# A selective-scan kernel: the last two inflow products of each unit made one operation of 1024 columns

### Which function is being tuned?

```python
dA = jnp.exp(delta[..., None] * A)
dBx = delta[..., None] * Bm[:, :, None, :] * x[..., None]
def step(h, inputs):
    dA_t, dBx_t, C_t = inputs
    h = dA_t * h + dBx_t
    y_t = jnp.einsum('bdn,bn->bd', h, C_t)
    return (h, y_t)
...
x = x + 0.5 * _L0_ffn_ref(_layernorm(x, axis=-1), ...)
x = x + _L0_attn_ref(_layernorm(x, axis=-1), ...)
x = x + 0.5 * _L0_ffn_ref(_layernorm(x, axis=-1), ...)
```

### Which lines change?

The first and the second inflow stay as they are. The third and the fourth become one operation of 1024 columns in the place of the third: SPREAD is read twice (a broadcast), the third inflow goes into the INFLOW bank, the fourth is written over SPREAD itself. For that the two banks change places (6 and 7), so that the pair is contiguous. The fourth scan reads its inflow from SPREAD, and the next unit's `spread` waits for the fourth scan instead of the fourth inflow. The allowance in `room` grows by 16, so the router's pieces may be cut at other places.

```diff
+LAST_PAIR = 2
...
-    return 147 * n + 95 * own - 650 - LENGTH_ON_DVE.get(m, 0)
+    return 147 * n + 95 * own - 634 - LENGTH_ON_DVE.get(m, 0)
...
-        Y_FFN, Y_MIX, SPREAD, INFLOW = bank[:, 4, :], 5, bank[:, 6, :], bank[:, 7, :]
+        Y_FFN, Y_MIX, SPREAD, INFLOW = bank[:, 4, :], 5, bank[:, 7, :], bank[:, 6, :]
...
                 if u:
-                    pe.wait_ge(s_dbx, WAYS * u)
+                    pe.wait_ge(s_scan, WAYS * u)
...
-                dve.tensor_tensor(INFLOW, SPREAD, rep[n % 2][WAYS + c], ALU.mult).then_inc(s_dbx, 1)
+                if c < LAST_PAIR:
+                    dve.tensor_tensor(INFLOW, SPREAD, rep[n % 2][WAYS + c], ALU.mult).then_inc(s_dbx, 1)
+                else:
+                    pair = rep_dx[n % 2][:, c * BLK:(c + 2) * BLK].rearrange("p (c t) -> p c t", c=2)
+                    dve.tensor_tensor(bank[:, 6:8, :], SPREAD.unsqueeze(1).broadcast_to([P, 2, BLK]), pair, ALU.mult)\
+                        .then_inc(s_dbx, 2)
...
-                dve.wait_ge(s_dbx, WAYS * u + c + 1)
+                dve.wait_ge(s_dbx, WAYS * u + (c + 1 if c < LAST_PAIR else WAYS))
...
-                dve.tensor_tensor_scan(state[WAYS * (u % U_RING) + c], decay[WAYS * (u % D_RING) + c], INFLOW,
+                dve.tensor_tensor_scan(state[WAYS * (u % U_RING) + c], decay[WAYS * (u % D_RING) + c],
+                                       INFLOW if c < WAYS - 1 else SPREAD,
...
-                    dbx(m, LATE_SCANS[s])
+                    if LATE_SCANS[s] == LAST_PAIR:
+                        dbx(m, LAST_PAIR)
                     scan(m, LATE_SCANS[s])
```

### What did one profiled run look like?

How to read it: one execution, slowest core, us unless ns; L and a number is a source line. 1 busy time by engine, 2 the same in 40 slices (tenths; PEclk the granted TensorE clock), 3 DMA queues, 4 the chain that set the end, 5 groups by cost and what they waited for, 6 DMA issues and landing times. The chain is left out here.

```text
span 1988.7 us, 25159 instructions
## 1 busy us (share of the span) xinstructions
PE 1918.3 (96%) x7920; PEld 818.3 (41%) x7920; DVE 1662.0 (84%) x2557; ACT 1240.5 (62%) x1865; POOL 1627.4 (82%) x1622
## 2 busy tenths in 40 slices
PE   9999999999999999999999999999999999999999
PEld 4443443444334443443434434444344334334444
DVE  5737889899998999998999899998998988988533
ACT  5436767667666676675666666677666666565322
POOL 3646999988898899977989899789888897889455
PEclk9999999999999999999999999999999999999999
DMA  6002002100020002000200020002100020010000
GB/s 247 1 1 74 22 22 59 42 19 26 24 73 22 17 27 80 22 22 22 74 27 22 22 74 22 27 27 62 35 20 24 27 75 27 16 29 15 1 6 6
DMA packets 30278, 72.59 MB, mean 37 GB/s; under 512 B 4672, under 2 KB 5440, under 8 KB 27712
## 3 DMA queue, kind: packets, MB, share of 16 engines
q1 hardware_dynamic: 30144, 70.98, 11.1%
HBM read 62.58 MB, written 8.39 MB: 36 GB/s over the span
## 5 line engine op out<-in xcount | busy, mean ns | idle before, releaser
L1099 POOL TENSOR_TENSOR hid<-hid,rw 128x512 f32<-128x512 f32 x704 | 890.8, 1278 | 177.2 <-DVE hid L955 116.1
L795 ACT ACTIVATE silu_g<-bank 128x512 f32<-128x512 f32 x736 | 426.4, 596 | 612.3 <-PE bank L498 604.8
L498 PE MATMUL bank<-hid,wd 128*128 128x512 f32 x1472 | 759.0, 600 | 3.2 <-POOL hid L1099 2.8
L1110 POOL TENSOR_TENSOR arena<-arena 128x512 f32<-128x512 f32 x512 | 651.6, 1273 | 106.4 <-DVE arena L984 46.5
L955 DVE SCALAR_TENSOR_TENSOR hid<-bank,silu_g 128x512 f32<-128x512 f32 x736 | 488.9, 681 | 247.4 <-PE bank L498 140.8
L498 PE MATMUL bank<-xh,wu_high 128*128 128x512 f16 x1440 | 431.3, 381 | 37.3 <-DVE hid L955 34.5
L498 PE MATMUL bank<-xh,wg_high 128*128 128x512 f16 x1472 | 441.0, 381 | 18.1 <-ACT silu_g L795 15.7
L974 DVE TENSOR_TENSOR bank<-bank,arena 128x512 f32<-128x512 f32 x512 | 355.3, 694 | 32.4 <-PE bank L498 25.6
L984 DVE TENSOR_TENSOR_SCAN arena<-arena,carry,bank 128x512 f32<-128x512 f32 x256 | 327.7, 1280 | 9.0
L498 PEld LDWEIGHTS bank<-hid,wd 128*128 128x128 f32 x1472 | 272.6, 191 | 149.7 <-issue 50.2
L787 ACT ACTIVATE arena<-arena,a_neg 128x512 f32<-128x512 f32 x512 | 327.3, 710 | 1.5 <-DVE arena L984 0.2
(11 more groups left out here) (110 smaller groups left out, 837.1 us busy)
## 6 DMA issues: line engine op xcount, KB each, us to landing
arena<-bc_rows SPq DMA_DIRECT2D x128, 256.0 KB, 3.6
arena<-delta_rows SPq DMA_DIRECT2D x8, 1024.0 KB, 5.7
arena<-dx_rows SPq DMA_DIRECT2D x8, 1024.0 KB, 7.5
arena<-weights_in SPq DMA_DIRECT2D x11, 512.0 KB, 10.9
wd<-wd_in SPq DMA_DIRECT2D x2, 1472.0 KB, 12.8
delta_rows<-m_sq SPq DMA_DIRECT2D x32, 64.0 KB, 1.7
dx_rows<-m_cent SPq DMA_DIRECT2D x32, 64.0 KB, 1.7
bc_rows<-bc_sb SPq DMA_DIRECT2D x8, 256.0 KB, 2.0
```

The source lines that it names most:

```text
L498: return pe.matmul(dst, lhsT, rhs, start=start, stop=stop)
L795: act.activation(silu_g[to, t % S_RING * BLK:(t % S_RING + 1) * BLK], bank[of, at(("g", t)), :], ACT.Silu, scale=1.0 / WS).then_inc(s_silu, 1)
L1099: pool.tensor_tensor(h, h, rw[:, j % 2 * BLK:(j % 2 + 1) * BLK], ALU.mult).then_inc(s_hid, 1)
L1110: pool.tensor_tensor(s, s, c_row[u % C_RING], ALU.mult).then_inc(s_term, 1)
```

### What were the times without the change?

| what | value |
|---|---|
| time, median of three | 1989.13 us |
| profiled execution, its own time | 1990.47 us |
| span of its trace | 1988.7 us |
| TensorE (PE) busy | 1918.3 us, 96% |
| VectorE (DVE) busy | 1662.0 us, 84% |
| GpSimd (POOL) busy | 1627.4 us, 82% |
| PE waits for `prod` on DVE (hid L955) | 36.3 us in 40 waits |
| DVE idle before `prod`, ended by PE or by the silu on ACT | 140.8 and 97.4 us |
| a DVE multiplication of 512 columns (L852) | 676 ns |
| a DVE multiplication of 256 columns (L871, by denom) | 450 ns |
| stretch 170 to 600 us: PE busy, DVE busy | 415.55 and 388.49 of 430 us |

### What happened to the run time?

Change in run time: -0.36%.

With the change the kernel takes 1980.99 us (median of 6 runs, 1977.64 to 1985.01); the kernel before, beside it on the same chip, 1988.6 us (6 runs, 1986.8 to 1990.44). The ratio is 0.9964, with a 95% interval of 0.9949 to 0.998: 7.6 us faster. The prediction was 1994 us, slower.

What follows compares the result with a forecast made beforehand. The prediction took TensorE, busy for 96% of the span, to bound the kernel. About 13 us lost and 9 gained made it 4 to 5 us slower, 1994 us, with a range of 1978 to 2006.

Steps and rivals of the forecast that it cites:

- the later release counted as a loss on top: At the next unit's spread: release about 1.05 us later, some 20 units losing 0.5 to 0.8 us each, 10 to 16 us.
- the way to the other side: TensorE's stand at the spread only replaces one at the next up products; about 1981 us; chance of faster 0.34.
- more slow products after longer stands: On TensorE behind the spread: a few slow products after longer stands, counted within the 10 to 16 us lost.
- the saved time: On VectorE, the pair at 1.2 us saves about 0.17 us in a unit, 22 us over 128.
- VectorE's saved time worth 8 to 10 us: Some 40 stretches where TensorE waits for VectorE, mainly at up products, each give back about a quarter of a microsecond.
- the pieces of the router's chain: In the router: its pieces move a little with the larger allowance, which may go either way; no size given.

### Why was the prediction wrong?

The forecast was 4 to 5 us slower (1994 us); measured were 7.6 us faster (ratio 0.9964, 0.9949 to 0.998).

**The main cause.** VectorE gets through its part of each unit 0.200 us sooner (4.785 against 4.984 us from the multiplication of slot 1 to the end of the fourth scan), and where VectorE is behind, TensorE waits that much less: at one spread 1.38 us, against 1.58 with the later release alone. (The spread is TensorE's product that lays a unit's rows of B over the partitions.) With the change's order and release kept, and VectorE's stretch lengthened by a short extra operation to 5.072 us, the kernel took 1.0006 times the kernel before (0.9998 to 1.0015): the gain is gone, at the same mean granted clock as the change's (0.9976 and 0.9975). At 5.271 us it took 1.0088 times. A part of the gain, estimated below, comes by way of a higher granted clock.

**The step that failed: the later release counted as a loss on top.** The forecast was that the next unit's spread, which now waits for the fourth scan, comes about 1.05 us later and costs some 20 units 0.5 to 0.8 us each, 10 to 16 us in all. The delay was right: at the spread between units 15 and 16 TensorE stood 1.38 us instead of 0.33. The loss was not. In those units VectorE is the one that is late, and it does not wait for that spread: it has a multiplication left behind the fourth scan, and TensorE, held up at the spread, only arrives later at the up product, where it would have stood for VectorE anyway. The units of four slots got 6.1 us longer, those of five slots 11.7 us shorter. The release alone, moved in the kernel before, gave 0.9995 (0.9986 to 1.0004), no net loss: TensorE's waits at the spread grew by 12.6 us and those for VectorE's gate multiplication fell by 10.1, while VectorE's own waits for the spread stayed at 25.1 us against 25.6. The prediction named this as the way to the other side, at 1981 us, and took it for the less likely; it added two waits of one late engine as though they lay behind each other. It also expected more slow products after longer stands, where the granted clock came out higher (below).

**A term that was mis-sized: the saved time.** The forecast put the saving at 0.17 us, all of it in the pair being one operation (about 1.2 us for 1388 ns; it took 1223). Its own 0.9 ns a column would have made the pair 1.15 us and the saving 0.23; from 694 and 1223 ns a further column costs 1.03 ns. The saving is 0.200 us, and only 0.064 of it is the pair. With the third and fourth inflows made one behind the other as two operations, the stretch is 4.848 us and the kernel takes 0.9962 times the kernel before (0.995 to 0.9974), as fast as the change within the intervals. The other 0.136 us is a hand-over that went: a scan that waits for the inflow just ahead starts 0.03 us behind its end, one whose inflow was made earlier starts 0.09 us ahead of the end of the operation in front; and inflows side by side overlap by 0.10 us. What the merging itself gives the kernel's time is too little for these runs to show.

The Trainium skill, "VectorE: DVE Perf Modes", section "The DRAIN you can't avoid", reports eight copies that took the same time with a semaphore after each as with one after the last, so that the semaphore costs nothing extra there; its section "Rules for kernel authors" says to minimize the count of operations and not the semaphores. For this chain the trace differs from that rule: the same count of operations, in an order with one wait on the operation just ahead fewer, took 0.136 us less in each unit, and one operation fewer 0.064. The same page of the Trainium skill, section "The TRN2 errata — SBUF-src ops pay a fixed extra latency per instruction", gives a float32 `tensor_tensor` addition (N + 151) cycles at 0.96 GHz, which for the multiplications here makes an estimate of 691 and 1224 ns for 512 and 1024 columns; the trace agrees (694 and 1223 ns).

**What was right, and what only looks so.** The forecast had VectorE's saved time worth 8 to 10 us, at the up products. Its size was near: from the later release alone (0.9995) to the change (0.9964) it is about 6 us. Its place was not: the waits at the up products did fall from 34.5 to 22.9 us, but with the later release alone, which saves VectorE nothing, they fell to 24.3 as well. The saved time shows at the spread, where TensorE's products wait 11.8 us against 15.2 with the release alone. That the pieces of the router's chain, which the larger allowance may cut at other places, would move the time little either way was right: with the allowance of before the rest of the change gave 0.9962 (0.995 to 0.9975).

**The clock's part.** The granted clock of TensorE is at 1.2 GHz instead of 2.4 for a few us after some long stands. Over a run it came to 0.9947 on average in 15 runs of the kernel before and 0.9975 in the six of the change. One place is the unit of five slots near 1700 us: before, TensorE stands 2.10 us at an up product, and a pair of gate products behind takes 1.06 us where another takes 0.59.

```profile
1704.74 0.60 PE L498 MATMUL bank<-xh,wu_high 128*128 128x512 f16 x2 [2.10 <-DVE hid L955]
...
1706.63 1.06 PE L498 MATMUL bank<-xh,wg_high 128*128 128x512 f16 x2
...
1710.10 0.59 PE L498 MATMUL bank<-xh,wg_high 128*128 128x512 f16 x2
```

The unit, from 1696.2 to 1712.3 us before, takes 16.10 us at a granted clock of 0.89; after, from 1692.5 to 1705.8 us, 13.30 us at 1.00, where the stand is split in two of about 1 us.

How much of the gain comes this way can be estimated from the single executions. Among the 15 of the kernel before, a straight line gives 1.8 us less for each 0.001 of granted clock; among the six of the change, 1.9 us. By that, 0.9975 against 0.9947 is worth about 5 of the 7.6 us, an estimate, as the two sets did not run side by side. Side by side on one chip, at a granted clock of 0.996 (to three places), the kernel before took 1987.7 to 1989.5 us (four executions), the later release alone 1990.3 and 1990.8, the change with the allowance of before 1987.1, and the change with the pair as two operations 1985.9 and 1986.0. So at an equal clock the later release costs about 2 us and VectorE's shorter stretch, in the new order, brings 3 to 5, estimates from these few executions. The release alone ran at 0.9966 on average, by the same line some 3 us better than 0.9947, which gives those 2 us back. The higher clock by itself is not the cause: the release alone ran at 0.9966 and the change with the short extra operation at 0.9976, and neither was faster than the kernel before. Why the later release goes with a higher clock was not separated by a run; the split stand above is one instance.

### What carries over to other kernels?

Where one engine is late, the waits for it do not add up: a release that comes later, in front of a stand which would have followed anyway, mostly moves that stand, so follow the late engine's own chain from wait to wait and ask whether that gets shorter. On an engine that runs a chain of short operations, look at the hand-overs before merging: an operation that waits for the one just ahead of it starts after its end, an independent one before it, and putting independent work between the two can be worth more than one operation fewer.

### What did the hardware show that was not expected?

A scan whose two inputs both lie in SBUF took 1641 ns in the median, up to 2324, where the same scan with its inflow in PSUM takes 1220 ns in every unit. The shortest took 1209 ns, so writing over its own inflow does not make a scan slow by itself. In the same run GpSimd's product of the hidden rows rose from 1278 to 1474 ns on average, and the kernel took 1.0614 times as long. The Trainium skill, "SBUF — State Buffer", section "SBUF: two separate sides", describes one port pair that an operation of VectorE with two SBUF inputs and an operation of GpSimd that reads SBUF can only hold in turns. That both engines' times grew together agrees with it; no run here took GpSimd's work away to show it.
